# Last expert stage of a two-layer decoder: experts regrouped by batch, a layer norm on another engine, softmax sums ahead of the last values

## The diff under test

In cross attention the sums of the second batch's last two slices go in front of its last two weighted values, and of the first batch's output products; VectorE takes the first reciprocal of the second batch ahead of the first batch's residual. In layer 1 ScalarE does the layer norm in front of the last experts (scale and shift), and GpSimd multiplies the shift. The second batch's output and residual go ahead of the first hidden product. Hidden products use eight bank entries in place of three in rotation; GpSimd, not VectorE, makes the hidden shift. The first batch's second products go by expert instead of by chunk; they and the second batch's are taken up between transposes; the last expert and the last layer norm of the second batch are in two halves, with a store for each. 14 of the stage's 39 constant products stay. The diff, cut to its core:

```diff
-        HB = (0, 2, 6)
+        HB = (0, 2, 6, 4, 0, 6, 2, 0)
+        LAST_PARTS = ((0, CB), (CB, CB + 2), (CB + 2, NT))
+        CMB_BANK = ((6, 7, 2, 3), (0, 1, 6, 7))
...
-                    values(0, 0)
+                    sums(0, 0)
+                    weighted(0, 0)
                     for c in range(3):
                         for g in range(G):
                             scores(1, c, g)
                         if c < 2:
-                            values(0, c + 1)
-                    values(1, 0)
-                    values(1, 1)
+                            sums(0, c + 1)
+                            weighted(0, c + 1)
+                    sums(1, 0)
+                    weighted(1, 0)
+                    sums(1, 1)
+                    sums(1, 2)
                     output_half(0, 0)
                     output_half(0, 1)
-                    values(1, 2)
+                    weighted(1, 1)
+                    weighted(1, 2)
...
-                if c >= 3:
-                    pe.wait_ge(s("f_hn"), F_DONE(c - 2))
+                if c == 3:
+                    pe.wait_ge(s("x_up"), NT * 5)
+                elif c == 5:
+                    pe.wait_ge(s("f_hn"), F_DONE(3))
+                elif c == 6:
+                    pe.wait_ge(s("fsub"), 1)
+                elif c == 7:
+                    pe.wait_ge(s("f_hn"), F_DONE(5))
                 for v in range(2):
-                    i = mm(ps[:, HB[c % 3] + v, :], xnchunk(c), w1_sb[:, v * 512:(v + 1) * 512], start=True, stop=True)
+                    i = mm(ps[:, HB[c] + v, :], xnchunk(c), w1_sb[:, v * 512:(v + 1) * 512], start=True, stop=True)
...
+            def f_router(cs):
+
+                for c in cs:
+                    pe.wait_ge(s("xnT"), 2 * 5 + c // CB + 1)
+                    i = mm(ps[:, 2, c * FE:(c + 1) * FE], xnchunk(c), rwgb[:, 0:FE], start=True, stop=True)
+                i.then_inc(s("fl_ps"), 1)
...
-            def f_down(c):
-
-                pe.wait_ge(s("f_hT"), 8)
-                if c >= 2:
-                    pe.wait_ge(s("f_cmb"), c - 1)
-                else:
-                    pe.wait_ge(s("f_hn"), F_DONE(6))
-                for e in range(FE):
+            def f_expert(b, e, js, bank):
+
+                for j in js:
                     for v in range(2):
-                        i = mm(ps[:, 6 + c % 2, e * P:(e + 1) * P], hidT[0][:, 2 * e + v, c * P:(c + 1) * P],
+                        i = mm(ps[:, bank, j * P:(j + 1) * P], hidT[b][:, 2 * e + v, j * P:(j + 1) * P],
                                w2_sb[:, (2 * e + v) * P:(2 * e + v + 1) * P], start=(v == 0), stop=(v == 1))
                 i.then_inc(s("f_o_ps"), 1)
...
+            def f_expert_first(e):
+
+                pe.wait_ge(s("f_hT"), 2 * e + 2)
+                pe.wait_ge(s("f_hn"), F_DONE(6 if e < 2 else 7))
+                f_expert(0, e, range(CB), CMB_BANK[0][e])
+
+            def f_expert_second(e):
 
                 pe.wait_ge(s("f_hT"), 8 + 2 * e + 2)
-                for j in range(CB):
-                    for v in range(2):
-                        i = mm(ps[:, e, j * P:(j + 1) * P], hidT[1][:, 2 * e + v, j * P:(j + 1) * P],
-                               w2_sb[:, (2 * e + v) * P:(2 * e + v + 1) * P], start=(v == 0), stop=(v == 1))
-                i.then_inc(s("f_oe_ps"), 1)
-
-            keep_warm(10, 2)
+                if e == 2:
+                    pe.wait_ge(s("f_cmb"), 1)
+                if e < FE - 1:
+                    f_expert(1, e, range(CB), CMB_BANK[1][e])
+                else:
+                    pe.wait_ge(s("f_cmb"), 2)
+                    f_expert(1, e, range(0, 2), CMB_BANK[1][e])
+                    pe.wait_ge(s("f_cmb"), 3)
+                    f_expert(1, e, range(2, CB), CMB_BANK[0][2])
+
+            keep_warm(7, 2)
             output_half(1, 0)
+            keep_warm(4, 2)
             turn_batch(5, 0, 3)
+            output_half(1, 1)
             keep_warm(3, 2)
             pe.wait_ge(s("in_late"), 16 * 2)
             f_hidden(0)
-            output_half(1, 1)
...
-            keep_warm(2, 5)
             f_hidden(3)
-            turn_batch(5, 1, 5)
-            keep_warm(4, 4)
+            pe.wait_ge(s("f_hn"), F_DONE(1))
+            turn_batch(5, 1, 0)
+            f_hidden(4)
+            pe.wait_ge(s("f_hn"), F_DONE(2))
             pe.wait_ge(s("rwgb"), 2)
-            pe.wait_ge(s("xnT"), 2 * 5 + 2)
-            for c in range(NT):
-                mm(ps[:, 4, c * FE:(c + 1) * FE], xnchunk(c), rwgb[:, 0:FE], start=True, stop=True)
-            mm(ps[:, 4, NT * FE:(NT + 1) * FE], ones, rwgb[:, FE:2 * FE], start=True, stop=True).then_inc(s("fl_ps"), 1)
-            keep_warm(4, 5)
-            f_hidden(4)
-            keep_warm(8, 5)
-            f_turn(0, range(2))
+            mm(ps[:, 2, NT * FE:(NT + 1) * FE], ones, rwgb[:, FE:2 * FE], start=True, stop=True)
+            f_router(range(NT))
             f_hidden(5)
-            f_turn(0, range(2, 4))
+            f_turn(0, range(1))
             f_hidden(6)
-            f_turn(0, range(4, 6))
+            f_turn(0, range(1, 4))
             f_hidden(7)
-            f_turn(0, range(6, 8))
-            pe.wait_ge(s("f_hn"), F_DONE(6))
-            keep_warm(4, 6)
-            f_down(0)
-            f_down(1)
-            pe.wait_ge(s("f_hn"), F_DONE(7))
-            keep_warm(4, 0)
+            f_turn(0, range(4, 5))
+            f_expert_first(0)
+            f_turn(0, range(5, 7))
+            f_expert_first(1)
+            f_turn(0, range(7, 8))
+            f_expert_first(2)
             f_turn(1, range(2))
-            f_down(2)
+            f_expert_first(3)
             f_turn(1, range(2, 4))
-            f_down(3)
-            f_turn(1, range(4, 5))
-            f_expert(0)
-            f_turn(1, range(5, 6))
-            f_expert(1)
+            f_expert_second(0)
+            f_turn(1, range(4, 6))
+            f_expert_second(1)
             f_turn(1, range(6, 8))
-            f_expert(2)
-            f_expert(3)
+            f_expert_second(2)
+            f_expert_second(3)
...
+            def x_norm(b):
+
+                act.wait_ge(s("shift5"), b + 1)
+                for c in range(CB * b, CB * b + CB):
+                    A(xn_tm[:, c, :], x_tm[:, c, :], ACT.Identity, scale=rstd[:, c:c + 1],
+                      bias=shift5[:, c:c + 1]).then_inc(s("xn"), 1)
+
+            x_norm(0)
             copy_batch(5, 0, 3)
+            x_norm(1)
...
             f_norm(0)
+            copy_batch(5, 1, 0)
             f_norm(1)
-            copy_batch(5, 1, 5)
             f_norm(2)
             f_norm(3)
             act.wait_ge(s("fsub"), 1)
             A(fsm[:, :, :], fsm[:, :, :], ACT.Exp).then_inc(s("fexp"), 1)
-            for q in range(4):
+            f_norm(4)
+            for q in range(3):
                 f_relu(0, q)
-            f_norm(4)
+            f_norm(5)
+            f_relu(0, 3)
             f_relu(0, 4)
+            f_norm(6)
             f_relu(0, 5)
-            f_norm(5)
+            f_norm(7)
             f_relu(0, 6)
             f_relu(0, 7)
-            f_norm(6)
-            f_norm(7)
             for q in range(8):
                 f_relu(1, q)
...
+                if k == 5:
+                    V.tensor_scalar(shift5[:, sl], mv[:, sl, 0], -1.0, None, ALU.mult)
+                V.tensor_scalar(veps[:, sl], mv[:, sl, 1], 1e-5, None, ALU.add).then_inc(s("veps"), 1)
...
+                def reciprocal(b, h):
 
                     dve.wait_ge(s("x_sum"), 24 * l + 12 * b + 12)
-                    for h in halves:
-                        half_of = slice(h * 256, h * 256 + 256)
-                        src, r = ps[:, SUM_BANK[b], half_of], rsx[:, half_of]
-                        if l == 0:
-                            link(V.tensor_scalar(r, src, 1e-9, None, ALU.add))
-                            src = r
-                        link(V.reciprocal(r, src))
-                        if h == 0:
-                            dve.wait_ge(s("x_pv"), 24 * l + 12 * b + 12)
-                        V.tensor_tensor(attnT[:, b, half_of], ps[:, V_BANK[b], half_of], r, ALU.mult).then_inc(s("x_at"), 1)
+                    half_of = slice(h * 256, h * 256 + 256)
+                    src, r = ps[:, SUM_BANK[b], half_of], rsx[:, half_of]
+                    if l == 0:
+                        link(V.tensor_scalar(r, src, 1e-9, None, ALU.add))
+                        src = r
+                    link(V.reciprocal(r, src))
+
+                def normalise(b, h):
+
+                    half_of = slice(h * 256, h * 256 + 256)
+                    dve.wait_ge(s("x_pv"), 24 * l + 12 * b + 12)
+                    V.tensor_tensor(attnT[:, b, half_of], ps[:, V_BANK[b], half_of], rsx[:, half_of],
+                                    ALU.mult).then_inc(s("x_at"), 1)
...
-                normalise(0, (0, 1))
+                for h in range(2):
+                    reciprocal(0, h)
+                    normalise(0, h)
```

(175 more changed lines are left out.)

43 lines of the change are left out of this document (2 added, 41 removed).

## The program it belongs to

```python
def _L1_ffn_ref(h, router_w, rn_g, rn_b, w1, ln_g, ln_b, w2, on_g, on_b):   # 4 experts, D=128, hidden 256
    h_norm = layer_norm(h, rn_g, rn_b)
    g = softmax(einsum('bsd,ed->bse', h_norm, router_w))
    top2_w, top2_idx = top_k(g, 2)
    top2_w = top2_w / (sum(top2_w) + EPS_GATE)
    hid = einsum('bsd,edh->bseh', h, w1)
    hid = relu(layer_norm(hid, ln_g, ln_b))          # over each expert's 256 hidden units
    expert_out = einsum('bseh,ehd->bsed', hid, w2)
    out = sum(top2_w * expert_out of the two best experts)
    return layer_norm(out, on_g, on_b)
x = x + _L1_xattn_ref(_layernorm(x), ctx_1024, ...)
x = x + _L1_ffn_ref(_layernorm(x), ...)
```

## Baseline

| what | before |
|---|---|
| median of 3 runs (lowest to highest) | 380.27 us (379.22 to 381.11) |
| profiled execution, its own time | 380.06 us |
| span of that execution in the trace | 378.3 us |
| TensorE matmuls, busy | 339.2 us (90%) |
| VectorE, busy | 264.8 us (70%) |
| ScalarE, busy | 147.2 us (39%) |
| GpSimd, busy | 63.5 us (17%) |
| from 300 us on: granted TensorE clock | 1.00 but for 322 to 333 us (0.84) and the tail after TensorE's last work (0.64) |

### Its profile

How to read it: one execution, slowest core, us unless ns; L and a number is a source line. 1 busy time by engine, 2 the same in 40 slices (tenths; PEclk the granted TensorE clock), 3 DMA queues, 4 the chain that set the end, 5 groups by cost and what they waited for, 6 DMA issues and landing times.

```text
span 378.3 us, 5666 instructions
## 1 busy us (share of the span) xinstructions
PE 339.2 (90%) x2132; PEld 200.1 (53%) x2132; DVE 264.8 (70%) x687; ACT 147.2 (39%) x291; POOL 63.5 (17%) x72
## 2 busy tenths in 40 slices
PE   8878868969999999999999989999999999798990
PEld 2644656636663443454458655556535334365880
DVE  5489966897748445867975565887784258867585
ACT  1587650304521645244410234113315440559530
POOL 5206435000015200110000110000130001522311
PEclk9999998999999999999999999999999999899996
DMA  7710000000001000000000030000000000000000
GB/s 217 260 58 3 0 0 2 0 0 2 0 2 29 2 0 3 0 2 0 1 0 2 2 112 2 0 3 2 2 0 0 2 2 1 0 1 3 2 28 28
DMA packets 5214, 7.25 MB, mean 19 GB/s; under 512 B 1347, under 2 KB 4035, under 8 KB 5059
## 3 DMA queue, kind: packets, MB, share of 16 engines
q1 hardware_dynamic: 5187, 6.89, 5.6%
HBM read 6.36 MB, written 0.52 MB: 18 GB/s over the span
## 4 chain that ended last, share of the span: by engine, by line
PE 56%; DVE 18%; issue 4%; ACT 2%; POOL 1%; POOLq 0%; DVEq 0%; ACTq 0%
PE ps L621 4%; PE ps L774 4%; PE ps L776 4%; PE ps L799 4%; PE ps L602 3%; PE ps L867 3%; PE ps L327 3%; PE ps L634 3%; PE ps L638 2%; PE ps L891 2%; DVE fst L1829 2%; PE ps L538 2%; PE ps L988 2%; DVE st L1404 2%; DVE mxp L1558 2%
## 5 line engine op out<-in xcount | busy, mean ns | idle before, releaser
L327 PE MATMUL ps<-half 128*128 128x512 bf16 x188 | 50.8, 401 | 1.3 <-POOL xnT L1981 1.1
L1471 DVE TENSOR_REDUCE Mx<-ps 128x4 f32<-128x1024 f32 x32 | 37.3, 1217 | 10.5 <-PE ps L454 10.5
L1947 POOL TENSOR_TENSOR rstd<-veps,half 128x4 f32<-128x4 f32 x12 | 12.3, 1026 | 191.9 <-DVE veps L1409 173.7
L1558 DVE TENSOR_REDUCE mxp<-ps 128x8 f32<-128x616 f32 x32 | 24.7, 796 | 13.5 <-PE ps L602 13.5
L327 PEld LDWEIGHTS ps<-half 128*128 128x128 bf16 x188 | 19.2, 107 | 25.3 <-issue 11.2
L1080 ACT ACTIVATE xnT<-ps 128x512 f32<-128x512 f32 x12 | 7.2, 597 | 52.7 <-PE ps L333 52.7
L454 PE MATMUL ps<-bd,Qp 128*128 128x512 f32 x64 | 22.2, 440 | 3.0 <-DVE Mx L1471 2.0
L602 PE MATMUL ps<-Kbd,Qh_f 32*128 32x308 f32 x128 | 22.1, 456 | 0.8 <-DVE mxp L1558 0.6
L621 PE MATMUL ps<-Qh_f,Kbd 32*103 32x512 f32 x96 | 22.3, 624 | 0.3
L1776 DVE TENSOR_TENSOR big<-ps,Wtab 128x512 f32<-128x512 f32 x32 | 19.8, 681 | 1.2 <-PE ps L867 1.2
L1264 ACT ACTIVATE aux<-ps 103x512 f32<-103x512 f32 x32 | 16.8, 598 | 9.1 <-PE ps L622 9.1
(11 more groups left out here) (337 smaller groups left out, 723.0 us busy)
## 6 DMA issues: line engine op xcount, KB each, us to landing
wm_sb<-wm_dram SPq DMA_DIRECT2D x1, 1728.0 KB, 7.4
wm_sb<-w_dram SPq DMA_DIRECT2D x2, 512.0 KB, 4.1
cst<-consts_dram SPq DMA_DIRECT2D x1, 576.0 KB, 6.7
x_tm<-x_dram SPq DMA_DIRECT2D x2, 256.0 KB, 3.2
rowsb<-rows_dram SPq DMA_DIRECT2D x1, 512.0 KB, 7.6
wb_sb<-wb_dram SPq DMA_DIRECT2D x1, 512.0 KB
out_dram<-bd_f SPq DMA_DIRECT2D x2, 256.0 KB, 2.2
wr_sb<-wr_dram SPq DMA_DIRECT2D x1, 320.0 KB, 6.9
```

The costliest lines, as they stand in the source:

```text
L327: mm(ps[:, bank, 0:cols], const16[:, 0:P], const16[:, 0:cols], start=True, stop=True)
L1471: V.tensor_reduce(Mx[:, j, b, 4 * g:4 * g + 4], ps[:, pair:pair + 2, :].rearrange("p v (h n) -> p (v h) n", n=NS), AXX, ALU.max).then_inc( ...
L1558: V.tensor_reduce(mxp[:, b, j, 64 * u:64 * u + 64:HD].rearrange("p (v h) -> p v h", v=2), ps[:, bank:bank + 2, 0:4 * NC].rearrange("p v (h ...
```

## Expected

No engine was full; a chain of waits through the chunk loop bound the hidden stage, with ScalarE the limit afterwards. 8.7 + 1.2 - 0.6 = 9.3 us off 380.27 gave 371.0 us, range 366.0 to 376.0.

## On the chip

The edit saved 2.7% of the run time.

The kernel after takes 370.27 us (median of 4 runs, 368.68 to 371.62) against 380.69 us before on the same chip; the ratio is 0.973, 95% interval 0.968 to 0.978. The profiled execution took 370.06 us, with a span of 368.3 us, 10.0 us shorter than before.

The account below looks back on a forecast made before the run.

Parts of the forecast that it names:

- The hidden stage: Layer 1's last experts: the last hidden normalisation ends at 344.9 us instead of 353.56, 8.7 us earlier.
- ScalarE then becomes the limit.: Hidden stage: from about 323.5 us, eight normalisations of 1.94 us and eight first-batch ReLUs of some 0.74 us set the end.
- The first hidden product "hardly moves": Start of the hidden stage: 317.56 us before, estimated 317.8 after, as ScalarE's layer norm starts behind GpSimd's two steps.
- The second batch's residual: VectorE, hidden stage: it moves from 321.53 us, behind the first statistics, to about 317.8 us.
- Behind the last normalisation: Tail to VectorE's end, 22.1 us before: TensorE sets the pace to about 361, end near 365.8, another 1.2 us off.
- Layer 0: Cross attention there: the first batch's residual waits for a reciprocal and its layer norm moves back, 0.6 us lost.
- The clock, the named way to a slower end: Experts' products: with 25 constant products gone, a halved clock costs 15 us more, about 386 us; slower had chance 0.08.

## Afterwards

### Why the prediction was right, and where it was not

The main cause of the measured outcome: the last experts' hidden stage, from the first statistics to the last normalisation, fell from 34.01 to 24.20 us, because two limits that lay on top of each other were lifted together. One is VectorE's program: it stopped for GpSimd in five of eight chunks (0.44 to 1.12 us each) and carried the ranking, the second batch's residual and a layer norm in between. The other is the order of TensorE's and ScalarE's work with its banks, in which hidden products waited for normalisations (2.10 us in the longest case). With the hidden shift put back on VectorE alone the stage took 30.16 us and the kernel 376.15 us. With the shift moved to GpSimd in the kernel before, and nothing else, the stage took 31.18 us in the profiled execution, where VectorE now waited for hidden products, and the kernel 379.43 us, no difference that can be told; moving the ranking too gave 381.17 us. So relief of VectorE pays 5.9 us in the new order (4.9 us between runs of like granted clock) and next to nothing in the old one, and the new order with the stops left in it gives only 4.2 us (376.15 us against 380.31 us of the kernel before, measured beside it, tail included). That the clock fell in the kernel before (0.95 over the stage) can account for 2.83 of the 9.81 us at most: in the execution of 31.18 us the granted clock stood at 1.00 through the stage, as in the kernel after. Which of the new order's parts (banks, the transpose ahead of the fifth hidden product, ReLUs between normalisations) does most was not separated. Nor was the share of the earlier residual and of the layer norm given to ScalarE, which relieve VectorE too: every run of the new order has them, and none of the old.

The forecast was 371.0 us, the result 370.27. The total is nearer than its terms, in part by luck. Between the two traces the last normalisation came 8.6 us earlier (forecast 8.7), what follows it gave 3.2 us (forecast 1.2), layer 0 lost 1.25 us (forecast 0.6), and 0.55 us were lost ahead of any changed work. Step by step:

- **The hidden stage, forecast at 8.7 us.** The last normalisation came 8.6 us earlier (40.70 us from the first reciprocal of layer 1's cross attention, against 49.30; this mark is used below too). The size held by luck, as its terms were off against each other. ScalarE's first hidden normalisation began 0.8 us later than assumed, and the sum left out a copy, an exponential and two waits of ScalarE in between (0.60, 0.30, 0.75 and 0.32 us). But it put all eight ReLUs of the first batch ahead of the last normalisation, where two follow it (1.5 us), and ScalarE's instructions overlap a little (three normalisations took 5.57 us, not three times 1.94).
- **"ScalarE then becomes the limit."** This fell as worded. ScalarE was nearly full (21.27 of 24.20 us), but so were TensorE (22.69) and VectorE (20.84). The chain of waits runs through TensorE, and VectorE still has a hold on the pace: 2.8 us of ranking put back between the statistics lengthened the stage by 1.51 us.
- **The first hidden product "hardly moves", forecast 0.2 us later.** It came 1.28 us later, 14.58 us behind the mark instead of 13.30. Two paths reach it nearly together. On one, the first batch's residual waited for the moved reciprocal (it began 7.92 instead of 6.77 us behind the mark), and ScalarE's layer norm took 1.65 us, where VectorE's took 1.11. On the other, the second batch's last output product now stands ahead of it in TensorE's queue, with three constant products, and the forecast did not count them: with the old order of cross attention put back the residual began at 6.76 us, and the first hidden product still came at 14.54 us.
- **The second batch's residual.** Forecast to move up to about 317.8 us; it came 3.08 us earlier from the mark (320.26 in the trace of after, 321.53 before), less than the 3.7 us forecast. What moved it is its place ahead of the hidden products; the reciprocal's move had no part in it, as with the old order of cross attention put back it began 14.15 us behind the mark, and 14.19 us in the kernel after.
- **Behind the last normalisation, forecast 1.2 us.** This term was mis-sized: it gave 2.8 us to VectorE's end, and 0.4 us more from there to the span's end. TensorE, forecast to set the pace and to end 16.1 us behind the last normalisation, took 13.83 us (14.48 before), and from TensorE's end to VectorE's it was 5.47 us (forecast 4.8, before 7.62). This is read from the traces; the halved tail was not run by itself.
- **Layer 0, forecast 0.6 us lost.** The term was mis-sized: 1.25 us were lost. The early reciprocal pushed the first batch's layer norm back, and TensorE's expert products behind it. With the old order of cross attention put back the kernel took 368.16 us, and the expert products came 13.75 us behind layer 0's first reciprocal work, as before the change, where the kernel after has 15.00. So one part of the change costs time, and layer 1 gained nothing from it either: what its second batch won on VectorE, its first batch lost. The other 0.55 us ahead of layer 1 arose before any changed work, and the two traces differ there in where the granted clock fell (0.83 from 60 to 70 us before; 0.78 from 50 to 60 us and 0.94 from 70 to 100 us after).
- **The clock, the named way to a slower end.** The granted clock stood at 1.00 through the hidden stage after, with 25 fewer constant products, and at 0.84 from 322 to 333 us before. Taking only those 25 products out of the kernel before gave 381.33 us, with two hidden products at 3.6 to 3.7 us instead of 2.5 and 1.9. In the kernel after they could be left out, and the waits that they stood in had shrunk: TensorE's longest wait in the stage was 2.10 us before and 0.69 us after. The Trainium skill says, in "TensorE: Matmul & The Clock Gate", section "What's actually happening", that the throttled state is the default and that activity releases it; the traces agree, in that every fall in this stage (a mean of 0.95 over the stage before, 0.90 without the 25 products, 0.94 with the shift back on VectorE) came in or behind a wait of TensorE.

The Trainium skill also says, in the same page's section "Architectural detail: the array is 16× 32×32, not 1× 128×128", that VectorE and ScalarE take their queues strictly in order. The trace agrees: with the shift on VectorE, the third and the fourth chunk's statistics, whose hidden products were done, stood behind it for 1.12 us each, and a chunk took 3.23 us there instead of 2.02.

### What to carry to other kernels

In an engine's in-order queue, a small instruction that waits for another engine holds back all the ready work behind it; where that engine can finish the job itself (here a product of 0.20 us on GpSimd), let it do so. But count the waits of every engine in the loop first: the same relief was worth 5.9 us in one order of work and nothing measurable in the other, because the next queue took over the wait. And judge each part of a bundle by itself: the attention order cost over 1 us inside a change that gained 10.

### What the hardware showed that was not expected

GpSimd's groups in the kernel after, 304 to 369 us (line, operation, output<-inputs, shapes, count; busy, mean ns; idle time before, releaser):

```profile
L2068 POOL TENSOR_TENSOR frs<-fve,half 128x4 f32<-128x4 f32 x8 | 8.2, 1031 | 6.4 <-DVE fve L1875 6.4
...
L2084 POOL TENSOR_TENSOR f<-f,half 128x8 f32<-128x8 f32 x1 | 1.6, 1637 | 0.0
L2070 POOL TENSOR_TENSOR fnm<-fnm,frs 128x4 f32<-128x4 f32 x8 | 1.6, 198 | 0.6
L2096 POOL TENSOR_TENSOR rstd<-veps,half 128x2 f32<-128x2 f32 x2 | 1.4, 708 | 8.0 <-DVE veps L1901 8.0
```

The lines with `half` among their inputs are powers of -0.5, L2070 is a product. A power of 4 elements a partition took 1.03 us, of 2 elements 0.71 and of 8 elements 1.64, while a product of 4 took 0.20 us. So the root costs about 0.16 us for each element of a partition ((1.637 - 0.708) / 6, an estimate from these rows), and the halved last layer norm also gets a root that is 0.3 us shorter.

The same wait does not always lower the clock. In the kernel before with only the hidden shift moved to GpSimd, TensorE waited 1.32 and 1.39 us for ScalarE, and the granted clock stayed at 1.00; with the ranking moved too, the waits were 1.32 and 1.38 us, and the hidden product behind them took 3.53 us instead of 1.88, at a clock of 0.83 from 333 to 343 us. These two kernels spread over more than 6 us in ten runs each (377.03 to 383.26 and 377.47 to 383.92 us), the kernel before over 2.8 us in nineteen beside the first of them. A run's time goes with its mean granted clock: with only the shift moved, from 377.03 us at 0.988 to 383.26 us at 0.962. The clock alone is not the whole of that spread: with the ranking moved too, runs at 0.971 took 380.79 to 383.40 us.
